# Weight sums, first keys' product and weight pieces in another place in a one-core perceiver layer

## The edit

Three lists are reordered. VectorE does the sum of the gate weights in front of the first value copy, and those of the up and down weights in front of the second one. TensorE does the first keys' product in front of the transposes of x (with 8 instead of 9 matmuls that keep it warm), and two pieces of `wqk` stand between the mixed steps and behind them. ScalarE puts the two weights into head order by halves of the columns, in eight copies instead of four, and the first half of a keys' copy stands ahead of the copy of x's transposes.

```diff
--- before.py
+++ after.py
@@ -407,21 +407,22 @@
 
             def head_order(dst, src):
 
-                for k in range(KT):
-                    act.activation(dst[:, k, :].rearrange("p (m a d) -> p m a d", m=KT, a=H // KT),
-                                   src[:, k, :].rearrange("p (m d a) -> p m a d", m=KT, d=DH), ACT.Copy).then_inc(by_head, 1)
+                for m in range(KT):
+                    for k in range(KT):
+                        act.activation(dst[:, k, m * P:(m + 1) * P].rearrange("p (a d) -> p a d", d=DH),
+                                       src[:, k, m * P:(m + 1) * P].rearrange("p (d a) -> p a d", d=DH), ACT.Copy)\
+                            .then_inc(by_head, 1)
 
             act.wait_ge(ld["wk"], 16)
             head_order(wk_head, wk_sb)
             act.wait_ge(ld["wq"], 16)
             head_order(wq_head, wq_sb)
 
-            def k_copy(m):
+            def k_copy(m, par):
                 act.wait_ge(k_proj, m + 1)
-                for par in range(PAR):
-                    act.activation(kz[:, m, :, par * L:(par + 1) * L], bank(6 + m).rearrange("p (b t) -> p b t", b=NB),
-                                   ACT.Identity, bias=kbias[:, par, m:m + 1], scale=par_mask[:, par:par + 1])\
-                        .then_inc(k_evac, 1)
+                act.activation(kz[:, m, :, par * L:(par + 1) * L], bank(6 + m).rearrange("p (b t) -> p b t", b=NB),
+                               ACT.Identity, bias=kbias[:, par, m:m + 1], scale=par_mask[:, par:par + 1])\
+                    .then_inc(k_evac, 1)
 
             def xt_copy(b):
                 act.wait_ge(xt_done, b + 1)
@@ -433,11 +434,13 @@
                 act.activation(q_t[:, b, m, :], bank(Q_BANK[b][m], L), ACT.Identity,
                                bias=bqk_sb[:, 0, m:m + 1]).then_inc(q_evac, 1)
 
+            act.wait_ge(kbias_done, 1)
+            k_copy(0, 0)
             xt_copy(0)
-            act.wait_ge(kbias_done, 1)
-            k_copy(0)
+            k_copy(0, 1)
             q_copy(0, 0)
-            k_copy(1)
+            k_copy(1, 0)
+            k_copy(1, 1)
             q_copy(0, 1)
             xt_copy(1)
             q_copy(1, 0)
@@ -569,7 +572,7 @@
                 return mm(dst, src, ident, start=True, stop=True, is_transpose=True)
 
             pe.wait_ge(consts, 4)
-            keep_warm(9, 0)
+            keep_warm(8, 0)
 
             def project_k(m):
 
@@ -900,17 +903,18 @@
                     last = mm(bank(GATE_BANK[r], D), hq_t[:, r, f, :], wt[:, f, :], start=(f == 0), stop=(f == FT - 1))
                 last.then_inc(down_done, 1)
 
-            xn_turn(0)
             pe.wait_ge(ld["ctx"], 16)
             pe.wait_ge(by_head, KT)
             project_k(0)
-            pe.wait_ge(by_head, 2 * KT)
+            xn_turn(0)
+            pe.wait_ge(by_head, 3 * KT)
             project_q(0, 0)
             l1_quad_masks(0, 0)
             project_k(1)
             pe.wait_ge(q_evac, 1)
             pe.wait_ge(k_evac, PAR)
             l1_quad_scores(0, 0)
+            pe.wait_ge(by_head, 4 * KT)
             project_q(0, 1)
             pe.wait_ge(k_evac, KT * PAR)
             pe.wait_ge(q_evac, KT)
@@ -930,10 +934,14 @@
             l1_quad_scores(1, 0)
             shift_turn(0)
             wqk(range(2, 3))
-            for u in range(2, NL1):
-                l1_l2(u, u - 2)
+            l1_l2(2, 0)
+            l1_l2(3, 1)
+            wqk(range(3, 4))
+            l1_l2(4, 2)
+            l1_l2(5, 3)
+            wqk(range(4, 5))
             l2_quad(0, 2)
-            wqk(range(3, 6))
+            wqk(range(5, 6))
             project_v(0)
             shift_turn(1)
             wqk(range(6, 7))
@@ -1304,12 +1312,12 @@
             shifts(0)
             maxima(1, range(NL1))
             shifts(1)
+            weight_sum(0)
             v_copy(0)
-            weight_sum(0)
+            weight_sum(1)
             pv_copy()
+            weight_sum(2)
             v_copy(1)
-            weight_sum(1)
-            weight_sum(2)
             thresholds()
             normalise(0)
             ternary_low(0)
```

## The program it belongs to

```python
# x: (2, 256, 256), context: (2, 4096, 256), 16 heads of 16 channels, float32
def xattn(x, ctx):                   # causal: 256 queries see the first 256 keys
    q, k, v = x @ Wq.T + bq, ctx @ Wk.T + bk, ctx @ Wv.T + bv       # by heads
    p = softmax(mask(q @ k.T / sqrt(16)))
    return (p @ v) @ Wo.T + bo
def attn(x):                         # causal, one head of 1024 channels
    return softmax(mask((x @ wq.T) @ (x @ wk.T).T / 32)) @ (x @ wv.T) @ wo.T
def weight_quant(w):
    scale = 1 / clip(mean(abs(w)), 1e-5)
    return clip(round(w * scale), -1, 1) / scale
def act_quant(x):
    scale = 127 / clip(max(abs(x), axis=-1), 1e-5)
    return clip(round(x * scale), -128, 127) / scale
def bitlinear(x, w): return act_quant(x) @ weight_quant(w).T
x = x + xattn(layernorm(x), context)
x = x + attn(layernorm(x))
x = x + bitlinear(silu(bitlinear(x, w_gate)) * bitlinear(x, w_up), w_down)   # inner 1024
```

## Where the time went without the edit

| what | value |
|---|---|
| time, median of 3 | 118.31 us (116.45 to 118.72) |
| time of the profiled execution, and its span | 116.97 us, 114.6 us |
| TensorE busy | 97.2 us (85%) |
| VectorE, ScalarE, GpSimd busy | 70.6, 48.9, 25.5 us |
| granted TensorE clock, mean of the span | 0.97 |
| chain that ended last, by engine | TensorE 66%, VectorE 16%, ScalarE 6%, DMA 3% |
| TensorE's longest wait | 3.0 us, once, for the weight sums (line 1290) |
| context, from issue to landing | 5.6 us (issued at 1.29 us) |

### Its profile

How to read it: one execution, slowest core, us unless ns; L and a number is a source line. 1 busy time by engine, 2 the same in 40 slices (tenths; PEclk the granted TensorE clock), 3 DMA queues, 4 the chain that set the end, 5 groups by cost and what they waited for, 6 DMA issues and landing times.

```text
span 114.6 us, 1946 instructions
## 1 busy us (share of the span) xinstructions
PE 97.2 (85%) x764; PEld 68.4 (60%) x764; DVE 70.6 (62%) x160; ACT 48.9 (43%) x90; POOL 25.5 (22%) x51
## 2 busy tenths in 40 slices
PE   1969979978979899729999999997897988767990
PEld 1946326726537676526787688885776642325980
DVE  1445169947474470979906606573064989999991
ACT  3565510423364426610172222994502894553350
POOL 7252070001634118320052000001002012033300
PEclk9999999999999999985599999999999999999999
DMA  3999999996000000000000000000000000000013
GB/s 56 385 404 415 292 409 395 373 408 255 3 6 0 0 6 0 0 0 0 3 6 0 0 0 0 9 0 0 0 0 0 0 0 0 0 0 0 6 52 131
DMA packets 4928, 10.34 MB, mean 90 GB/s; under 512 B 440, under 2 KB 3512, under 8 KB 4408
## 3 DMA queue, kind: packets, MB, share of 16 engines
q1 hardware_dynamic: 4376, 9.44, 22.7%
q10 hardware_dynamic: 544, 0.79, 1.9%
HBM read 9.70 MB, written 0.52 MB: 89 GB/s over the span
## 4 chain that ended last, share of the span: by engine, by line
PE 66%; DVE 16%; ACT 6%; issue 5%; DMA 3%; POOL 2%; DVEq 0%; POOLq 0%
PE ps L617 13%; PE ps L569 7%; PE ps L706 5%; PE ps L754 5%; DVE wabs L1290 4%; PE ps L648 4%; PE ps L609 3%; PE ps L596 3%; PE ps L789 3%; DMA in_region<-x 3%; PE ps L807 3%; PE ps L900 3%; PE ps L577 3%; PE ps L831 2%; PE ps L698 2%
## 5 line engine op out<-in xcount | busy, mean ns | idle before, releaser
L1073 DVE TENSOR_REDUCE negmax<-ps 128x4 f32<-128x1024 f32 (+1 forms) x12 | 14.2, 1221 | 8.5 <-PE ps L648 7.1
L351 POOL TENSOR_TENSOR rstd<-vareps,mhalf 128x2 f32<-128x2 f32 (+1 forms) x7 | 4.7, 671 | 36.0 <-DVE vareps L1035 36.0
L456 ACT ACTIVATE probs_region<-ps 128x512 f32<-128x512 f32 x16 | 8.5, 600 | 4.6 <-PE ps L706 4.6
L380 POOL TENSOR_SCALAR_AFFINE_SELECT probs_region<-probs_region 128x256 f32<-128x256 f32 x16 | 6.5, 406 | 17.0 <-ACT probs_region L456 16.2
L617 PE MATMUL ps<-wqk_region 128*128 128x256 f32 x32 | 9.9, 443 | 0.0
L863 PE MATMUL ps<-tern,xq_t 128*128 128x512 bf16 x32 | 8.1, 380 | 1.8 <-ACT probs_region L497 1.3
L706 PE MATMUL ps<-q_region,k_region 32*128 32x256 f32 (+1 forms) x128 | 9.4, 357 | 0.0
L617 PE MATMUL ps<-wvo_region 128*128 128x256 f32 x32 | 7.8, 386 | 0.0
L617 PEld LDWEIGHTS ps<-wqk_region 128*128 128x128 f32 x32 | 6.6, 224 | 1.2 <-issue 0.3
L706 PEld LDWEIGHTS ps<-q_region,k_region 32*128 32x128 f32 x128 | 6.9, 204 | 0.3
L617 PEld LDWEIGHTS ps<-wvo_region 128*128 128x128 f32 x32 | 5.8, 190 | 1.1 <-issue 0.4
(11 more groups left out here) (145 smaller groups left out, 203.7 us busy)
## 6 DMA issues: line engine op xcount, KB each, us to landing
wqk_region<-w_q SPq DMA_DIRECT2D x1, 1024.0 KB, 7.5
wqk_region<-w_k SPq DMA_DIRECT2D x1, 1024.0 KB, 9.6
wg_sb<-wg_t SPq DMA_DIRECT2D x1, 1024.0 KB, 12.5
wu_sb<-wu_t SPq DMA_DIRECT2D x1, 1024.0 KB, 14.7
wd_sb<-wd_t SPq DMA_DIRECT2D x1, 1024.0 KB, 17.1
wvo_region<-w_v SPq DMA_DIRECT2D x1, 1024.0 KB, 10.3
wvo_region<-wo_t SPq DMA_DIRECT2D x1, 1024.0 KB, 11.9
in_region<-x SPq DMA_DIRECT2D x2, 256.0 KB, 4.6
```

The costliest lines, as they stand in the source:

```text
L380: pool.affine_select(out=diag, in_=diag, compare_op=ALU.is_ge, fill=0.0, base=0, pattern=[[0, HJ if unit[0] else PAR], [1, P]], channel_mu ...
L456: act.activation(l2_probs(b, L2_UNITS[b][n]), l2_bank(b, n), ACT.Exp, scale=X_SCALE)\
L1073: dve.tensor_reduce(dst, l1_keys(b, u), AX, ALU.max, negate=True).then_inc(l1_drained, 1)
```

## A guess before measuring

It took TensorE to lead the chain until 79 us, bound by VectorE around 48 us. Pause 3.0, clock 2.9, pieces 0.4, less front 0.3, gave 6.0 us: 118.3 to 112.3 us, within 110.4 and 114.6.

## Timing with the edit

Change in run time: -4.3%.

| | before | changed |
|---|---|---|
| time, median | 117.38 us (115.12 to 118.72, 4 executions) | 110.84 us (110.66 to 112.45, 4) |
| profiled execution, and its span | 116.97 us, 114.6 us | 110.83 us, 108.6 us |
| granted TensorE clock, mean of the span | 0.97 | 1.00 |

The ratio is 0.9568, with a 95% interval of 0.9436 to 0.9701.

The account below looks back on a forecast made before the run.

Parts of the forecast that it names:

- The pause: Before the product adding the weight sums over the partitions: TensorE's idle 3.0 us, 47.9 to 50.94 us, would go.
- The clock: Behind the pause: without it no fall of the granted clock to 0.50, worth 2.9 us in all.
- The piece-by-piece terms: Slow stretch matched with full-clock pieces: 0.9 us for four weight-product pieces, 1.0 for scores, 0.5 transposes, 0.5 the rest.
- what stood for the rest: Last part of the 2.9 us clock gain, beside four pieces, scores and transposes: 0.5 us.
- The pieces of the weight product put between the mixed steps: In TensorE's waits for ScalarE: one 0.5 us piece fits, one fits half; 0.7 us saved, 0.3 taken back by the first sum.
- The term that failed: The first sum, in front of the first value copy, takes back 0.3 us of the 0.7 us saved.
- The new order at the front: First keys' product can't start before the context lands at 6.9 us; x's copy waits behind a key copy: 0.3 us lost.
- The sum, 6.0 us: Whole kernel: 3.0 + 2.9 + 0.4 - 0.3 = 6.0 us saved, from 118.3 to 112.3 us.
- The rival: Clock falls all the same, pause returns before the attention transposes: about 117.5 us; within 2% was given 0.06.

## Afterwards

### Why the prediction was right

- **The main cause: VectorE's order of work cost 6.3 us in one place, half as waiting and half as clock.** With VectorE's new order alone and nothing else changed, the kernel took 110.42 us against 116.76 before; with all the rest of the change but the old order of the sums, it took 116.91 us in its shortest execution, and 118.73 to 118.85 in three that had, by their times and one profile, the slow front told in the last section.
- **The pause, forecast as 3.0 us, was right.** TensorE sat idle until 50.94 us for a product that needs all three weight sums, two of which VectorE began only when its second value copy had ended at 46.50 us. Put into VectorE's waits for the values, the last sum ends at 44.7 us; the product follows TensorE's own work without a gap and starts 3.02 us earlier against the work ahead of it.
- **The clock, forecast as 2.9 us from the same work in slow and fast stretches, was right in kind and 0.4 us small.** Behind the pause the granted clock read 0.50 (1.2 GHz) and four matmuls took 1.91 us; without the pause they took 0.97 at 1.00. The output projection moved 3.28 us more than the product over the partitions. That idleness is what the clock answered to was shown apart from the wait: with the wait kept and five spare matmuls in the pause, the clock stayed at 1.00 and the time fell to 113.83 us, with 3.12 us gained between the product and the output projection. The other 0.16 us come with the start from a standstill. The piece-by-piece terms held (0.94 us for the weight matmuls, 1.0 for the scores, 0.46 for the transposes); what stood for the rest, 0.5 us, was 0.45 for the next six weight matmuls (1.75 against 1.30) and another 0.47 for the product over the partitions itself (0.59 against 0.12; out of a standstill, but at 1.00, it took 0.39).
- **The pieces of the weight product put between the mixed steps, forecast as 0.7 us less 0.3, were worth 0.63 us in the traces before and after.** TensorE's wait of 0.69 us ahead of the last early scores is gone. The term that failed is the 0.3 us by which the first sum was to hold up the first value copy. It was nothing: in the changed kernel that copy started 0.11 us after TensorE's product for it had ended, as before, and the sum ended at about the same time as the product.
- **The new order at the front (keys' product first, then x's transposes), forecast as 0.3 us lost, lost 0.94 us: this step was mis-sized.** It was right that the first keys' product can't start before the context lands (it started at 7.00 us), and that the copy of x's transposes then waits behind a key copy. But that product took 2.00 us in the chain and not 1.72, the key copy 0.78 ahead of the 0.50 of x's copy, and the query product behind it, which used to follow the keys' product without a gap, started from a standstill at 10.50 instead of 9.79 us and took 1.10 instead of 0.86 us: 0.71 + 0.24 us. With the old front in the changed kernel the time was 110.01 instead of 110.84 us.
- **The sum, 6.0 us, met the trace's 6.00 us by luck, as the misses cancelled:** 0.64 us more lost at the front, 0.23 us more won by the pieces and 0.38 us more behind the pause, most of it the clock's. The forecast of 112.3 us was still 1.5 us above the measured 110.84, because the sum was taken off 118.3 us, a median which by its length was an execution with that slow front (the profiled one, without it, took 116.97); from 116.97 us the same sum gives 110.97, and the profiled execution of the changed kernel took 110.83. In shares, 112.3 was 5.1% below 118.3 us; the ratio, 0.9568, is 4.3%.
- **The rival did not come about: that the clock falls all the same, at a new wait ahead of the attention transposes, and the time stays at about 117.5 us.** TensorE did not wait there: the second normalised tile was written at 50.4 us (49.96 + 0.42) and the transposes started behind the scores at 50.61 us, so 0.2 us were left. The clock read 1.00 in every window from 35 to 61 us.

### What to carry to other kernels

A pause of TensorE, where TensorE bounds the kernel, should be priced twice: its own length, and what the clock takes from the work behind it; the second price is read by matching pieces of work in the slow stretch with the same pieces elsewhere, and here it was as large as the first. Look whether the engine that ends the pause was idle earlier with its inputs at hand, and move that work there, before the engine that is bound is touched. A reorder at the front of the chain moved this whole kernel one for one (0.94 us later in the first scores, and about 0.8 us in the time): follow who must copy the result before the next product, not only when the inputs land.

### What the runs showed of the hardware

- The price of idleness is not that of the wait. The same 3.0 us ahead of the product cost 3.1 us more when TensorE was idle in them than when five matmuls, whose result nobody used, filled all but 0.9 us: the granted clock read 0.50 behind the one and 1.00 behind the other.
- The front has two speeds, run by run, and the granted clock's row doesn't show which. In the profile of the kernel with only VectorE's order changed (chain), four transposes and the keys' product took 1.12 and 3.17 us:

```profile
7.42 1.12 PE ps L569 x4
8.54 3.17 PE ps L577 x4
```

  The kernel before took 0.66 and 1.72 us for them in its profiled execution, from the same 7.42 us on, and in both the windows read 1.00. The times fall in groups accordingly, as 110.33 to 110.50 and 112.38 us for this kernel. The Trainium skill (TensorE: Matmul & The Clock Gate, Part 1) says that the measure of activity runs free and doesn't start with the kernel, so that the point of transition varies from run to run. Two speeds of one and the same front would fit that, but as the row reads 1.00 at both, no run here shows a transition in it, and the cause stays open.
- What the pause costs in clock varies from run to run. Before the change the times had a third group, 115.12 to 115.55 us beside 116.45 to 116.80; the kernels without the pause had none. No profile caught one, but the mean granted clock is known of two: 0.983 in the execution of 115.35 us and 0.982 in that of 115.55, against 0.970 in those of 116.49 to 116.80. At 0.50 for the rest, that is an estimated 3.8 to 4.1 us of low clock instead of 6.9, which would shorten the work by about 1.4 to 1.5 us; the times differ by 0.9 to 1.5. So the low stretch was shorter there, and the 3.1 us above hold for executions like the profiled one.
